# A weighted sum over slots: the products written channel by channel instead of slot by slot

### Which function is being tuned?

```python
sv = jnp.sort(where(valid[..., None], x[:, None, :, :], big), axis=2)
m = valid.sum(-1)                      # number of neighbours of the node
for tau, wt in zip([0.25, 0.5, 0.75], [0.25, 0.5, 0.25]):
    pos = clip(tau * (m - 1), 0)
    lo, hi, frac = floor(pos), ceil(pos), pos - floor(pos)
    agg += wt * (gather(sv, lo) * (1 - frac) + gather(sv, hi) * frac)
out = x + agg
y = relu(out @ W1 + b1) @ W2 + b2
```

### Which lines change?

The product is written with the slots of one channel next to each other (`c k`), and the sum then reads them with unit stride; in return the product's output has a stride of n floats (n slots in reach: 7 to 10 in the quads, 7 to 161 in the singles). The input and the weights are read in the same order as before, through a pattern with one dimension more.

```diff
-                    span = slice(first * width, end * width)
-                    done(v.tensor_tensor(dst[:, span].rearrange("p (k c) -> p k c", c=C // groups),
-                                         src[:, span].rearrange("p (k c) -> p k c", c=C // groups),
-                                         wt.unsqueeze(2).to_broadcast([P, n * together, C // groups]), ALU.mult))
+                    weighted = dst[:, 0:n * width].rearrange("p (c k) -> p c k", k=n)
+                    lane_c = C // groups
+                    done(v.tensor_tensor(weighted.rearrange("p (j c) k -> p k j c", j=together),
+                                         src[:, first * width:end * width].rearrange("p (k j c) -> p k j c", k=n,
+                                                                                     j=together),
+                                         wt.rearrange("p (k j) -> p k j", j=together).unsqueeze(3).to_broadcast(
+                                             [P, n, together, lane_c]), ALU.mult))
                     get(dve, st.agg_begun)
                     dve.wait_ge(st.agg_stored, 16 * together)
                     result = st.agg[:].rearrange("p j c -> p (j c)") if groups == 1 else narrow_agg[:]
-                    done(v.tensor_reduce(result, dst[:, span].rearrange("p (k c) -> p c k", c=width), AX_X, ALU.add))
+                    done(v.tensor_reduce(result, weighted, AX_X, ALU.add))
```

### Where does the old version spend its time?

How to read it: one execution, slowest core, us unless ns; L and a number is a source line. 1 busy time by engine, 2 the same in 40 slices (tenths; PEclk the granted TensorE clock), 3 DMA queues, 4 the chain that set the end, 5 groups by cost and what they waited for, 6 DMA issues and landing times. The chain is left out here.

```text
span 3287.7 us, 16611 instructions
## 1 busy us (share of the span) xinstructions
PE 678.0 (21%) x2668; PEld 313.2 (10%) x2668; DVE 2575.2 (78%) x4172; ACT 537.1 (16%) x1073; POOL 1523.9 (46%) x1347
## 2 busy tenths in 40 slices
PE   5787777773200000000000000000030000000006
PEld 2333323331100000000000000000010000000004
DVE  5777778877787786776776583999969898988876
ACT  3555545441200000001001000000000000000102
POOL 0000000000078777777777777820722665475541
PEclk8998888896755555555555555555565555555556
DMA  3221121201011111111111111000000000010003
GB/s 111 86 86 63 58 77 66 86 29 32 18 37 31 34 34 35 35 36 35 47 35 36 38 26 27 17 7 1 21 7 10 18 18 19 19 24 25 23 21 77
DMA packets 113700, 123.76 MB, mean 38 GB/s; under 512 B 72117, under 2 KB 72400, under 8 KB 113634
## 3 DMA queue, kind: packets, MB, share of 16 engines
q0 software_dynamic: 45504, 59.69, 7.7%
q1 hardware_dynamic: 68130, 63.46, 5.8%
HBM read 99.66 MB, written 23.66 MB: 38 GB/s over the span
## 5 line engine op out<-in xcount | busy, mean ns | idle before, releaser
L1003 DVE TENSOR_TENSOR slots<-slots 128x768 f32<-128x768 f32 (+16 forms) x1234 | 942.6, 821 | 47.9 <-ACTq L1224 31.2
L1271 POOL DMA_INDIRECT gathering_qa<-x_rows,nbr_qa x360 | 407.3, 1132 | 109.7 <-issue 105.7
L529 PE MATMUL wide_ps<-slots,z 128*64 128x512 f32 x768 | 376.1, 641 | 114.7 <-DVEq L625 98.5
L1271 POOL DMA_INDIRECT gathering_sa<-x_rows,nbr_sa x290 | 354.4, 1222 | 88.4 <-issue 86.5
L1271 POOL DMA_INDIRECT gathering_sb<-x_rows,nbr_sb x284 | 325.2, 1145 | 86.5 <-issue 84.4
L1142 PE MATMUL turned_ps<-slots,shift_lanes 128*128 128x512 f32 x64 | 29.6, 625 | 1533.5 <-remote 1533.5
L515 POOL TENSOR_TENSOR rstd<-var,power 128x8 f32<-128x8 f32 x8 | 13.1, 1637 | 690.2 <-DVEq L728 690.2
L1271 POOL DMA_INDIRECT gathering_qb<-x_rows,nbr_qb x236 | 229.7, 973 | 71.9 <-issue 67.0
L1008 DVE COPY slots<-slots 128x256 f32<-128x256 f32 (+15 forms) x574 | 220.7, 423 | 0.0
L964 DVE MAX8 found<-keys_s 128x8 f32<-128x1024 f16 x102 | 125.3, 1228 | 69.7 <-remote 66.1
L964 DVE MAX8 found<-keys_q 128x8 f32<-128x1024 f16 x112 | 137.5, 1228 | 45.5 <-remote 29.5
(11 more groups left out here) (240 smaller groups left out, 2040.6 us busy)
## 6 DMA issues: line engine op xcount, KB each, us to landing
slots<-in_adj SPq DMA_DIRECT2D x8, 4096.0 KB, 12.8
key_rows<-key_out SPq DMA_DIRECT2D x8, 2048.0 KB, 7.0
gathering_qa<-x_rows,nbr_qa POOLq DMA_INDIRECT x360, 2.4
gathering_sa<-x_rows,nbr_sa POOLq DMA_INDIRECT x290, 2.5
gathering_sb<-x_rows,nbr_sb POOLq DMA_INDIRECT x284, 2.5
gathering_qb<-x_rows,nbr_qb POOLq DMA_INDIRECT x236, 2.4
x_sb<-in_x SPq DMA_DIRECT2D x8, 256.0 KB, 2.7
xT_sb<-in_xT SPq DMA_DIRECT2D x8, 256.0 KB, 3.6
```

Source lines behind the costliest of these rows:

```text
L529: mm = nc.tensor.matmul(wide_ps[0:C, bass.ts(g, 512)], z[:, j, :], adjT_sb[:, j, bass.ts(g, 512)], start=(j == 0), stop=(j == T - 1))
L1003: ops += [v.tensor_tensor(*three, op) for three in zip(*(pieces(ap, window) for ap in (view(dst, window, to), view(src, window, -src_from) ...
L1271: pool.indirect_dma_start(st.gathering[part][:, at * C:(at + 1) * C], None, x1_rows, bass.IndirectOffsetOnAxis(ap=st.nbr[part][:, j * st.h ...
```

### How fast was the old version?

| what | value |
|---|---|
| median of three runs | 3297.49 us |
| profiled execution, its own time | 3289.75 us |
| its span | 3287.7 us |
| VectorE busy | 2575.2 us (78%) |
| GpSimd busy | 1523.9 us (46%) |
| TensorE busy | 678.0 us (21%) |
| quads units, 1050 to 1900 us: VectorE / GpSimd busy | 604.61 / 664.09 us |
| singles units, 2250 to 3220 us: VectorE busy | 821.98 us |

### Faster or slower?

The kernel now needs 0.73% more time.

| | before | after |
|---|---|---|
| median | 3293.16 us (6 runs) | 3319.22 us (6 runs) |
| lowest to highest | 3288.60 to 3297.87 us | 3312.29 to 3320.25 us |
| ratio | | 1.0073, 95% interval 1.0057 to 1.0089 |
| profiled execution: time, span | 3289.75, 3287.7 us | 3320.24, 3318.1 us |

What follows compares the result with a forecast made beforehand. The prediction took VectorE to set the pace in the singles and GpSimd's gathers in the quads. Its sum was 3297.5 - 14 (singles' sum) + 2 (strided store), about 3285 us, range 3275 to 3303 us.

Steps and rivals of the forecast that it cites:

- The reordered sum runs at the product's rate, 14 us saved in the singles.: Sum in the singles: 0.625 ns a float saved over 22,480 floats, 14 us, all on the path.
- The write side has slack and absorbs most of the scattered stores, 2 us.: Product's strided store: mostly absorbed, since a copy stores a float every 0.57 ns, the product every 1.07 ns; 2 us charged.
- the strongest way to the other side: Strided write 1.1 ns a float dearer: singles' product grows 25 us, less 14 saved; slower by over 0.2% had chance 0.15.
- In the quads the wait for the gathers takes up whatever VectorE does.: Quads: GpSimd sets the pace, VectorE waits 177.7 us in all, so the sum's 16 us saved there gain nothing.
- rival of 3308 us: Dearer strided write in the singles' product, quads hiding theirs: kernel ends at 3308 us; slower by over 0.2% had chance 0.15.
- In the singles only short waits hold VectorE up.: Singles: only short waits after VectorE's own last instruction, so what it saves there, 14 us, ends the kernel earlier.
- The base of 3297.5 us.: Whole kernel: the starting time in the forecast's sum, from which 14 us were taken and to which 2 us were added.

### Why was the prediction wrong?

The forecast was 3285 us. It took the sum to save 14 us in the singles, where VectorE sets the pace, charged 2 us for the strided store of the product, and took every change in the quads to vanish in VectorE's wait for the gathers. Measured were 3319.22 us, and the ratio 1.0073 stands for 24 us more. Two steps failed: the store was far dearer than 2 us, and the quads didn't hide their part.

**The main cause.** GpSimd issues the gathers that set the pace of the 13 quads units, and a gather can't start its work while VectorE runs the product of two tensors, though it can while VectorE sums. The reordering moved VectorE's time from the sum to the product (in the quads -17.0 and +18.8 us), and in the profiled executions 15.0 us of that arrived in the kernel's time through the gathers. With the reordering in the quads alone the kernel took 13 us more and the gathers of the first half 423.6 us instead of 407.3; with it in full but the quads product issued as two instructions, the gathers took 408.4 us and the kernel stood at 1.0006 of before. The old strided sum issued twice, 45 us more of work, cost nothing; the old unit-stride product issued twice, 28 us more, cost 11 us.

The Trainium skill, page "SBUF — State Buffer", section "Who interferes with whom", says that a VectorE instruction with two inputs in SBUF contends with a GpSimd instruction that reads SBUF, that `tensor_reduce` never contends on trn2, and that the loser is blocked until the other instruction ends. The traces agree with all three, with the gather in the place of the GpSimd instruction: 3.60 us beside the product, 0.94 us beside the sum. The same section tells of a probe in which a `tensor_tensor` did not stall a DMA; the gathers here are DMAs, they were stalled, and the measurement decides. That what the gather is held at is its read of the list of indices is an inference; no run here separates it from its other steps.

**Point by point.**

- *The reordered sum runs at the product's rate, 14 us saved in the singles.* Right: 5619 ns for 5248 floats, 14.1 us over the singles.
- *The write side has slack and absorbs most of the scattered stores, 2 us.* Wrong, and the first step that failed. The product took 1.9 ns a float instead of 1.07, 10,007 ns for 5248, and 17.6 us more over the singles, which ate the 14.1 us saved and 3.4 us besides. The copy at 0.57 ns a float, from which the slack was read, stores with unit stride and says nothing of a strided write. The forecast had named a strided store of 1.1 ns more a float as the strongest way to the other side; the largest product paid 0.84 ns more. With the change in the singles alone the kernel took 5 us more. The same page of the Trainium skill, section "Door 1: The DMA port swizzle", says that SBUF has cachelines of 16 bytes and that each access which crosses to a new line pays a penalty; the strides here were 28 bytes and more, and both directions paid, 1.7 ns for a strided read and 1.9 ns for a strided write.
- *In the quads the wait for the gathers takes up whatever VectorE does.* Right for VectorE's own time (45 us more of summing vanished), wrong as a bound on the loss: VectorE's longer product held up GpSimd, and 15.0 us came of it. This is the second step that failed, and the larger one. The forecast's rival of 3308 us also had the quads hide theirs; it put 11 us on the singles, where 3.4 us of work came, and nothing on the quads.
- *In the singles only short waits hold VectorE up.* One was missed: before the change VectorE waits once for 31.2 us, until ScalarE has moved the data of the unit that is split into four groups. It waits 32.2 us after, so that this cost 1.0 us.
- *The base of 3297.5 us.* The length of the last stage went with TensorE's granted clock, on the same code: 77.9 us at 0.68 in the profile before, 85.8 at 0.50 after, 85.8 at 0.50 with the unit-stride product doubled and 79.3 at 0.61 with the sum doubled. Executions of the changed kernel alone lie at 3312 or at 3318 to 3320 us. So the 8.0 of the 30.4 us between the two profiled executions that lie in this stage should not be put down to the change. Whether the change makes the lower clock more frequent is not shown.

Of the 6.1 us lost between the quads and the last stage, 3.4 us are VectorE's own net work in the singles, 1.4 us the longest wait for gathers, in the first singles unit (49.8 to 51.2 us), and 1.0 us the wait for ScalarE. Why that longest wait grew stays open: it was 51.1 us too with the quads left as before and only the singles changed.

### What carries over to other kernels?

Turning an access pattern round moved the price of the stride from the reader to the writer and saved nothing, as the strided write (1.9 ns a float) was no cheaper than the strided read (1.7 ns). By these prices it would pay only if the data are read more often than they are written, or if the writer is off the path; no run here tried either. When VectorE waits for gathers issued by GpSimd, VectorE's slack was free for the sum, MAX8 and the like, but not for the product, the sort's min/max or its copies, which read one tensor only. So don't go by the number of inputs alone: look up the longest gathers in the timeline and see what VectorE ran beside them. Instructions that hold a gather and are longer than the spacing of the gathers (here 1.25 us) are worth cutting up: the same product in two halves made the old kernel 0.6% faster.

### What did the runs show of the hardware?

- A `tensor_tensor` of f32 into a stride of 28 bytes or more took 1.8 to 1.9 ns a float in nearly all shapes of 768 floats and more, against 1.07 at unit stride for 5248 floats (1.25 for 768). A sum over a stride of 64 bytes or more took 1.7 to 1.9 ns in these shapes, at unit stride 1.07 for 5248. One shape was dearer, 2.3 ns (1344 floats, 21 slots in reach, a stride of 84 bytes), in each of the three kernels that had it; it was not followed up.
- A gather instruction of GpSimd (0.94 us alone) that meets a VectorE product is held until it ends, then needs 0.7 to 0.8 us. A gap of 0.03 us between two products lets it through.
- The same holds for the min/max of the sort (two tensors in) and for its f32 copies (one in, one out): a gather beside a copy of 1.75 us took 2.17 us and ended 0.83 us after it. It doesn't hold for the sum (0.94 us beside one of 3.22 us) or for MAX8.
- Products of 1.0 to 1.5 us in place of one of 2.0 to 2.8 us took 13.0 us out of the gathers, at 1.7 us more of VectorE time (15.7 + 8.6 + 5.8 against 18.2 + 5.6 + 4.6 us).
